# One slot table for the attention pieces that VectorE computes beside the experts, in place of two

**Trace summary.** One profiled execution on the slowest core, in us unless ns is written; L12 is line 12 of the kernel. 1 busy time (PEld: TensorE's weight loads), 2 busy tenths in 40 slices (PEclk: granted clock), 3 DMA queues, 4 the chain that ended last, 5 costly groups with the idle time before them and its releaser, 6 DMA issues.

```text
span 1368.8 us, 17779 instructions
## 1 busy us (share of the span) xinstructions
PE 1229.4 (90%) x6928; PEld 930.4 (68%) x6928; DVE 743.4 (54%) x1712; ACT 420.4 (31%) x909; POOL 79.7 (6%) x69
## 2 busy tenths in 40 slices
PE   6889997999999999988788899979999999898887
PEld 5568574665866778767566766747668677787666
DVE  5554288686447446444534333977864464574451
ACT  3523021222332343433553421202223223423352
POOL 0000000000110120010000000000001101200000
PEclk9999998999999999999998999989999999999999
DMA  9100000000000000000000000000000000000000
GB/s 377 67 1 0 0 1 0 1 1 0 1 0 1 1 1 1 1 1 8 1 9 1 1 1 0 1 0 1 0 1 1 1 1 1 0 1 1 1 1 16
DMA packets 3410, 17.33 MB, mean 13 GB/s; under 512 B 256, under 2 KB 2304, under 8 KB 2816
## 3 DMA queue, kind: packets, MB, share of 16 engines
q1 hardware_dynamic: 2896, 14.12, 2.6%
q10 hardware_dynamic: 432, 2.08, 0.4%
HBM read 15.15 MB, written 1.05 MB: 12 GB/s over the span
## 4 chain that ended last, share of the span: by engine, by line
PE 54%; DVE 25%; issue 11%; ACT 8%; POOL 2%; DMA 0%; DVEq 0%; POOLq 0%; ACTq 0%
PE bank L656 50%; ACT scr L1248 3%; DVE scr L1741 3%; DVE scr L1740 3%; DVE scr L1758 2%; DVE scr L1757 2%; PE bank L673 2%; DVE XnT L1914 1%; DVE XnT L1916 1%; DVE scr L1683 1%; DVE scr L1725 1%; DVE scr L1518 1%; DVE stat L1510 1%; POOL rstd L2060 1%; ACT L1297 1%
## 5 line engine op out<-in xcount | busy, mean ns | idle before, releaser
L656 PE MATMUL bank<-pack,scr 128*128 128x512 f32 (+2 forms) x944 | 317.7, 489 | 12.3 <-ACT scr L1226 8.9
L656 PE MATMUL bank<-XnT,pack 128*128 128x256 f32 x1024 | 262.2, 398 | 21.5 <-DVE scr L1683 11.6
L656 PEld LDWEIGHTS bank<-pack,scr 128*128 128x128 f32 x944 | 180.3, 196 | 123.3 <-issue 93.1
L656 PE MATMUL bank<-scr,pack 128*128 128x256 f32 x944 | 232.8, 387 | 11.9 <-DVE scr L1683 11.0
L656 PEld LDWEIGHTS bank<-XnT,pack 128*128 128x128 f32 x1024 | 198.2, 198 | 59.4 <-DVE scr L1683 15.4
L656 PEld LDWEIGHTS bank<-scr,pack 128*128 128x128 f32 x944 | 181.0, 194 | 43.3 <-DVE scr L1683 14.3
L1683 DVE TENSOR_TENSOR scr<-bank,scr 128x256 f32<-128x256 f32 x112 | 47.3, 424 | 123.5 <-ACT scr L1297 121.5
L1248 ACT ACTIVATE scr<-bank,negmax 128x256 f32<-128x256 f32 (+1 forms) x256 | 82.7, 444 | 88.8 <-DVE negmax L1600 88.8
L1226 ACT ACTIVATE scr<-bank 128x512 f32<-128x512 f32 (+7 forms) x112 | 51.1, 473 | 191.1 <-PE bank L673 94.5
L1297 ACT ACTIVATE scr<-bank 128x256 f32<-128x256 f32 x112 | 42.0, 383 | 209.7 <-PE bank L656 165.1
L1598 DVE TENSOR_REDUCE negmax<-bank 128x2 f32<-128x512 f32 x64 | 43.8, 684 | 79.7 <-PE bank L656 79.7
(11 more groups left out here) (177 smaller groups left out, 1408.8 us busy)
## 6 DMA issues: line engine op xcount, KB each, us to landing
pack<-pack_dram SPq DMA_DIRECT2D x1, 6152.0 KB, 17.5
pack<-pack_dram SPq DMA_DIRECT2D x1, 2180.0 KB, 30.0
pack<-pack_dram SPq DMA_DIRECT2D x1, 1595.0 KB, 24.0
X<-x SPq DMA_DIRECT2D x4, 256.0 KB, 18.7
pack<-pack_dram SPq DMA_DIRECT2D x1, 1024.0 KB, 19.6
out_dram<-X SPq DMA_DIRECT2D x4, 256.0 KB, 2.1
pack<-pack_dram ACTq DMA_DIRECT2D x1, 975.5 KB, 7.2
pack<-pack_dram SPq DMA_DIRECT2D x1, 793.5 KB, 25.4
```

What stands on the lines that cost most here:

```text
L656: return pe.matmul(o, l, r, start=start, stop=stop, skip_group_check=True)
```

**Starting point.**

- median of 3 runs: 1366.85 us (1365.52 to 1370.69)
- profiled execution, time: 1370.69 us
- profiled execution, span: 1368.8 us
- PE busy: 1229.4 us (90%)
- DVE busy: 743.4 us (54%)
- ACT busy: 420.4 us (31%)
- chain that ended last: PE 54%, DVE 25%, issue 11%, ACT 8%
- lines 1740, 1741, 1757, 1758 (the pieces) in that chain: 3%, 3%, 2%, 2%

**Task.**

```python
def _L0_attn_b_ref(x, wq, wk, wv, wo, inv_freq):
    B, S, HIDDEN, H = (4, 512, 256, 16)
    ...
    q = apply_rope(q, inv_freq)
    k = apply_rope(k, inv_freq)
    scores = jnp.einsum('bshd,bstd->bsht', q, k) / jnp.sqrt(jnp.float32(HD))
    weights = jax.nn.softmax(scores, axis=-1)
    attn = jnp.einsum('bsht,bstd->bshd', weights, v)
    attn = attn.reshape(b, s, HIDDEN)
    return attn @ wo.T
...
    x = x + _L0_attn_a_ref(_layernorm(x, axis=-1), ...)
    x = x + _L0_ffn_ref(_layernorm(x, axis=-1), ...)
    x = x + _L0_attn_b_ref(_layernorm(x, axis=-1), ...)
    x = x + _L0_ffn_ref(_layernorm(x, axis=-1), ...)
```

**Patch.**

`token_heads` had two slot tables, one for sequences 0 and 2 and one for 1 and 3; now one serves all four. For sequences 0 and 2, `norm_t` moves from slot "f2" to "f0", `heads_in` from slot 2 to slot 0, the first piece from slot 2 to "f1", and the last piece from slot 8 to 7. For 1 and 3, `norm_t` and `heads_in` stay, pieces 1 to 4 and 6 to 9 move to the next slot in order (the first from 0 to "f1", the ninth from "f4" to 4), and pieces 5 and 10 to 16 stay. The arithmetic is the same.

```diff
             pieces = [("head_scores", 0, (s, a, h)) for a in range(NT) for h in range(HP)] \
                 + [("head_mix", 0, (s, a, h)) for a in range(NT) for h in range(HP)]
-            if s % 2 == 0:
-                beside = {"f2": [("norm_t", 2, s)], 2: [("heads_in", 0, s)]}
-                slots = [2, 2, "f3", 3, 3, "f4", 4, 4, "f5", 5, 5, "f6", 6, "f7", 7, 8]
-            else:
-                beside = {"f0": [("norm_t", 2, s)], 0: [("heads_in", 0, s)]}
-                slots = [0, "f1", 1, "f2", 2, 2, "f3", 3, "f4", 4, "f5", 5, 5, "f6", 6, 7]
+            beside = {"f0": [("norm_t", 2, s)], 0: [("heads_in", 0, s)]}
+            slots = ["f1", 1, "f2", 2, 2, "f3", 3, "f4", 4, 4, "f5", 5, 5, "f6", 6, 7]
             for slot, piece in zip(slots, pieces):
                 beside.setdefault(slot, []).append(piece)
             beside["down10"] = [("head_out_t", 0, s), ("head_out", 0, s), ("norm_x", 3, s)]
```

**Estimate beforehand.** VectorE was taken to bound the four phases, TensorE waiting on it; 2 x (-1.2 to +1.6) + 2 x (+1.8), less a little where the clock holds, gave about +2 us: 1368.5 us, range 1361 to 1377.

**Effect.** Slower: a run takes 0.78% more time than it did.

The changed kernel takes 1379.68 us (median of 7 runs, 1372.35 to 1380.36), the kernel before 1367.86 us (median of 7, 1365.52 to 1370.69): ratio 1.0078, 95% interval 1.0061 to 1.0093. The medians differ by 11.8 us. A ratio is estimated from all runs of the two kernels and can differ from the quotient of the medians, here by up to 0.24%. The same comparison once more gave 1.0120 (1.0093 to 1.0146) and medians 15.3 us apart. The range of the forecast, up to 1377, doesn't hold it.

The account below looks back on a forecast made before the run.

Parts of the forecast that it names:

- -1.2 to +1.6 us for each phase of sequences 0 and 2: Forecast's net change for each of these two phases, from reordering and clock; it enters the sum twice.
- the gain of 0.6 us in each phase of 1 and 3: Sequences 1 and 3: one 2.18 us softmax wait goes, TensorE about 2 us late for the first piece; net -0.6 us each.
- What bounds the phases: All four phases: VectorE is the limit, sixteen pieces, each a multiply and a reduce of 1.22 us; TensorE waits for products.
- the idle of 3.8 us for the normalised input: Sequences 0 and 2: TensorE runs out of work at 165.08, the normalised input is ready at 168.83, so 3.8 us idle.
- about 0 us: Sequences 0 and 2: rotation starts at about 172.2 instead of 175.98, but no net change at the phase's end.
- the half clock behind the idle: Sequences 0 and 2, behind the idle in front: perhaps +2.8 us in each phase.
- The wait before the last second half of the experts: All four phases: TensorE waits about 4 us for its product, then half clock expected, +1.8 us each.
- the credit of 3 us per phase of 0 and 2: End of phases 0 and 2: no idle there any more, giving back 3 us; the old stretch of 22 passes took 10.97 us.

**Why the prediction was wrong.**

The main cause: the new order moves TensorE's waits to places where they are longer, and TensorE then runs at half clock while it is the engine that everything waits for. The change acts in four phases, in which one sequence's attention over heads runs on VectorE in sixteen pieces beside another sequence's experts on TensorE. With filler matmuls (whose result nobody reads) in just two of TensorE's waits (17 passes where it waits for the normalised input of sequences 0 and 2, 20 before the last second half of each phase's experts), and nothing on VectorE or ScalarE altered, the changed kernel went from 1379.68 and 1378.57 us (two comparisons) to 1361.71 and 1355.62 us (two more), which is 0.42% and 0.54% below the kernel before on the same chip. Its four phases together went from 352.9 and 350.8 us to 338.3 us. The order of the pieces by itself is not what costs: the old order's phases add up to 338.2 us where no slow stretch stood at their end (two of them from one trace and two from another), so with the clock full both orders take the same. The half clock cost the new order 14.6 and 12.5 us in its two traces and the old order 5.9 and 1.4 us in its two; the differences are the 8.8 and 11.2 us by which the phases grew.

The forecast was +2 us, as a sum of -1.2 to +1.6 us for each phase of sequences 0 and 2 and +1.8 us for each of 1 and 3. That sum spans +1.2 to +6.8 us, and +2 is near its lower end; the gain of 0.6 us in each phase of 1 and 3 is not in it. The mechanism, half clock behind moved waits, was named; what failed are the sizes of three terms. Step by step:

- What bounds the phases was right: VectorE's chain of sixteen pieces, with TensorE close behind. The phases do decide: they grew by 8.8 and 11.2 us in two pairs of traces, beside medians that are 11.8 and 15.3 us apart. What is left of the medians is not seen in the phases.
- The order on VectorE for 1 and 3 was right in kind and small: one 2.18 us wait for the exponential went, a 2.05 us wait for the first product came. The forecast was -0.6 us, the trace shows -0.2 us (60.36 to 60.15 us from the projection to VectorE's last product).
- For 0 and 2 the idle of 3.8 us for the normalised input was foreseen and measured as 3.89 us. The step that failed first is what it was counted for: the forecast took "about 0 us" as the base and let the half clock behind the idle weigh as a mere possibility of +2.8 us in each of the two phases, which +2 us in all leaves next to nothing of. The trace shows that it is there and reaches the end of the phase: 16 projection passes in 7.86 us at a granted clock of 0.50 against 5.43 us with fillers, the rotation starting 1.35 us earlier instead of 3.8 us, the first piece 1.7 us later, VectorE's chain of pieces and products ending 2.4 us later. With fillers in that wait as well the two phases fell by a further 3.0 and 1.8 us.
- The wait before the last second half of the experts (the low-rank half of their last column tile) was foreseen at 4 us and measured as 4.52 to 4.53 us in all four phases. Its price was put at 1.8 us a phase, which counts 8 slow passes; the passes behind them were slow too. The trace shows TensorE reaching the transposes of the attention's output 3.6 to 3.7 us behind VectorE's last product, against 1.0 us where the clock was full: about 2.6 us. Fillers in this wait alone gave back 2.5, 2.7, 2.2 and 2.5 us (the transposes of the first phase came 75.2 us after its start instead of 77.7 us). With the new table for 1 and 3 only, the same wait cost 0.9 and 1.0 us: this price, too, changes with the execution.
- The third is the credit of 3 us per phase of 0 and 2, for a slow stretch of 22 passes at the end of the old phases that the new order avoids. The new order does avoid it (8.00 us in each trace). But the 10.97 us of the first trace of the kernel before are not a property of that kernel: a second trace of the unaltered program shows 8.00 us and a phase of 82.90 us instead of 85.84 us, and 9.38 us and 84.29 us for sequence 2. The credit was read from one execution; it was worth 5.9 us there and 1.4 us in the other.

With the terms as measured, the sum comes out: 4.8 us for the half clock in front and 9.8 us for the late one, 14.6 us in all, less 5.9 us for the old slow stretches is 8.7 us in the first pair of traces, where the phases grew by 8.8 us. Beside the lower end of the forecast's sum, +1.2 us, 4.8 us are missing there for the front term and 2.6 us for the late one (9.8 us in place of 4 x 1.8 us); in the second pair the credit is short as well (1.4 us in place of 6 us).

The Trainium skill, TensorE: Matmul & The Clock Gate, section "HAM oscillation — how this bites in real kernels", describes matmul groups that start at the lower clock after each longer wait of the engine. By that rule the trace agrees: 0.50 granted behind 3.89 us and 4.53 us of idle. The same page of the Trainium skill, section "What's actually happening", says that the number of matmuls at the lower clock differs between runs of the same kernel; the 10.97 us and 8.00 us of the unaltered kernel agree.

Open: the losses of the two tables don't add up in the measured times. The new table for 1 and 3 alone gave 1.0007 (0.998 to 1.0034), that for 0 and 2 alone 1.0006 (0.998 to 1.0031) and 1.0021 (0.9994 to 1.0049), both together 1.0078 and 1.0120. In the traces the phases of 0 and 2 cost the same alone as together (86.9 to 88.7 us in every trace with the new table and no fillers), but those of 1 and 3 grew by 1.9 us in all when they alone had the new table, and by 4.7 and 3.9 us beside the other two. What differs besides is the rest of the program, which the change doesn't touch and which took between 1013.7 and 1024.7 us in the traces of all these kernels. There, too, the clock differs: behind the last phase the same instructions took 353.7 us in both traces with the new table for 0 and 2 only, at a granted clock of 1.00 from 125 to 175 us behind that phase, and 358.4 and 358.5 us with both tables, at 0.90. Why the clock held in one case and not in the other is not shown.

**What to carry to other kernels.**

When two engines take turns at being the limit, list for each wait that a new order moves both its length and the granted clock behind it: a wait of TensorE that grew from 1.6 to 4.5 us cost 0.9 to 2.5 us a phase, though TensorE had had slack, because the slack was used up before the clock was back. Don't book as a gain or a loss a slow stretch that one trace of the old kernel shows; look for it in a second trace. And a wait that can't be removed can be filled: 20 filler passes in a wait of 4.5 us delayed the work behind it by less than 0.1 us and gave 2.2 to 2.7 us back.

**What the runs showed of the hardware.**

- The clock can fall without any long wait. In the old order with fillers TensorE's idles were 1.40, 1.72 and 0.77 us, with short groups between them, the granted clock was 0.79 in these 10 us and 0.50 in the next 6, and the next 22 passes took 10.71 us against 8.00 us. Behind a single wait of 2.38 to 2.40 us, in the old order's phases of 1 and 3, the clock mostly held: the 4 passes behind it took 1.13 us in nine of ten cases. In the tenth they took 1.46 us, and the granted clock in the 2 us from their start was 0.66.
- The rest of the program, the same instructions in every kernel here, varied by 11 us (1013.7 to 1024.7 us) between executions, about as much as the whole effect that was to be measured.
